# Constant matmuls in TensorE's pauses, a new instruction order and an earlier router transfer in a two-block vision transformer on eight cores

## The edit

- TensorE gets constant matmuls: `keep` multiplies a 128x128 tile of ones by itself into a bank that is free at that place, n times. Twelve run ahead of the first input (EARLY), and 73 in all stand at places named in the order as `keep_<step>_<tile>.<n>` (each digit behind the point is one call with that count). VectorE instead of GpSimd fills the ones, first of all.
- The transfers of the router's weights, ranks and selection stand ahead of those of the rotary tables and the third weight block; ScalarE's step on them (`rready`) stands ahead of the first exponential instead of behind the second.
- The residual's matmuls run by tile (`resid`), ahead of the loop instead of in its third step; the two output sums take banks 0 and 1, and `up` takes banks 2 to 5.
- The third expert's halves are made ahead of the loop (`high2`, `low2`).
- The last layernorm with gains is computed once per tile on VectorE; ScalarE copies its last 64 columns (`dup6`).
- LAG is 9 instead of 8; the share steps stand one place earlier in the loop.
- The order of all four engines is new, mostly by single tiles where it was by pairs. Smaller: the mask table is moved once and repeated on chip, the row scale is signalled separately, the two-share arithmetic has fewer steps, and ScalarE makes one GELU call of one column ahead of the loop.

```diff
-LAG = 8
+LAG = 9
+EARLY = 12
...
     "tensor": """
+        qk0.0 turn1.23 scores0.0 val0.01 turn0.0 scores0.1 qk0.1 turn0.1 quant.0 keep_turn0_0.1 val0.23 scores0.2
+        weight0.01 scores0.3 turn0.2 oturn0.0 weight0.2 oproj0.0 turn0.3 oturn0.12 weight0.3 oproj0.1 oturn0.3 rturn.0
+        oproj0.2 up.0 oproj0.3 rturn.1 keep_oturn0_2.2 up.1 rturn.2 keep_oturn0_3.4 up.2 keep_oturn0_3.94 hturn.0
+        keep_oturn0_3.2 down.0 keep_oturn0_3.4 hturn.1 keep_oturn0_3.2 down.1 rturn.3 keep_up_2.2 up.3 keep_up_2.7
+        turn3.01 proj1.0 hturn.23 keep_up_2.3 down.23 scores1.01 turn3.23 keep_down_2.8 weight1.0 proj1.1 weight1.1
+        oturn1.0 scores1.2 oproj1.0 oturn1.1 scores1.3 oproj1.1 weight1.2 keep_oturn1_0.5 weight1.3 oturn1.2
+        keep_oturn1_0.2 oproj1.2 turn5.01 keep_oturn1_0.2 oturn1.3 proj2.0 oproj1.3 turn5.2 scores2.01 keep_oturn1_2.6
+        turn5.3 turn2.0 proj2.1 turn2.1 weight2.0 scores2.2 weight2.1 scores2.3 turn2.2 oturn2.01 keep_weight2_0.4
+        weight2.2 turn2.3 oproj2.01 weight2.3 oturn2.2 keep_oturn2_0.2 turn6.0 oproj2.2 oturn2.3 turn6.1 logits.0
+        oproj2.3 resid.0 logits.1 keep_oturn2_2.3 resid.1 turn6.2 keep_oturn2_2.1 resid.2 turn6.3 logits.2 resid.3
+        logits.3
...
     "scalar": """
+        qk0_out.0 turn1_out.23 magnitude.0 rready.0 exp0.0 turn0_out.0 exp0.1 qk0_out.1 turn0_out.1 magic.0 high0.0123
...
             sp.dma_start(wo1[:, :, :], t["wo1"]).then_inc(IN["wo1"], 16)
+            for n, dst in (("router", router_in), ("ranks", ranks), ("select", select_in)):
+                sp.dma_start(dst[tuple(slice(None) for _ in dst.shape)], t[n]).then_inc(IN["router"], 16)
             for n, dst in (("rope_q", rope_q), ("rope_k", rope_k), ("allowed", allowed), ("quarter", quarter), ("proj", proj)):
...
-            for n, dst in (("router", router_in), ("ranks", ranks), ("select", select_in)):
-                sp.dma_start(dst[tuple(slice(None) for _ in dst.shape)], t[n]).then_inc(IN["router"], 16)
...
         def _(pe):
 
+            pe.wait_ge(C["ones"], 1)
+            for _ in range(EARLY):
+                nc.tensor.matmul(ps[:, 7, 0:128], ones[:, :], ones[:, :], start=True, stop=True)
...
+            def residual_turned(i):
+
+                pe.wait_ge(RT["hx"], i + 1)
+                if i == 0:
+                    pe.wait_ge(RT["hxz"], 1)
+                    pe.wait_ge(RT["raw"], 1)
+                for c in range(2):
+                    nc.tensor.matmul(ps[:, c, cols(i)], hx[:, i, c * K0:(c + 1) * K0], ident[0:R, 0:R],
+                                     start=(i == 0), stop=False)
+
+            def keep(bank, ready, n):
+
+                pe.wait_ge(*ready)
+                for _ in range(n):
+                    nc.tensor.matmul(ps[:, bank, 0:128], ones[:, :], ones[:, :], start=True, stop=True)
...
-                if j == 0:
-
-                    pe.wait_ge(RT["raw"], 2)
-                if j == 2:
-                    residual_turned()
+                if j in (1, 3):
+
+                    pe.wait_ge(RT["raw"], 2 + j // 3)
...
-            def residual_turned():
-
-                pe.wait_ge(RT["hx"], T)
-                pe.wait_ge(RT["hxz"], 1)
-                pe.wait_ge(RT["raw"], T)
-                for c in range(2):
-                    for i in range(T):
-                        nc.tensor.matmul(ps[:, 4 + c, cols(i)], hx[:, i, c * K0:(c + 1) * K0], ident[0:R, 0:R],
-                                         start=(i == 0), stop=False)
...
+            def last_columns_again(i):
+                act.wait_ge(*after(L6, "y", i))
+                nc.scalar.copy(y[:, i, D:2 * K0], y[:, i, K0:D]).then_inc(RT["dup"], 1)
...
-                parts = ((0, D, 0),) if L == L5 else ((0, D, 0), (K0, D, D))
-                for a, e, at in parts:
-                    nc.vector.scalar_tensor_tensor(y[:, i, at:at + e - a], x1[:, i, a:e], mv[:, i, 0:1], gains[:, g, a:e],
-                                                   ALU.subtract, ALU.mult).then_inc(vector_own, own_v.one())
+                nc.vector.scalar_tensor_tensor(y[:, i, 0:D], x1[:, i, :], mv[:, i, 0:1], gains[:, g, :],
+                                               ALU.subtract, ALU.mult).then_inc(vector_own, own_v.one())
```

More of the change, by code:

```diff
@@ L4 @@
 from contextlib import ExitStack
+from functools import partial
 F32 = mybir.dt.float32
@@ L52 @@
     "tensor": """
[L53 to L57, removed]
@@ L64 @@
[L64 to L67, removed]
+        masks.0 qk0_out.0 softmax0.0 val0_out.0 rparts.0 val0_out.1 softmax0.1 qk0_out.1 mean.0 val0_out.2 ternary.0
@@ new lines @@
+        val0_out.3 softmax0.2 norm0.01 softmax0.3 norm0.2 res0.0 rows.0 scale1.0 int1.0 norm0.3 res0.1 rows.1 scale1.1
+        res0.2 int1.1 rows.2 scale1.2 gated.0 int1.2 root2.0 gated.1 scale2.0 root2.1 res0.3 int2.0 scale2.1 rows.3
+        scale1.3 int2.1 res_f.0 int1.3 gated.2 res_f.1 root2.2 y3.01 gated.3 root2.3 scale2.23 int2.23 proj1_out.0
+        res_f.23 y3.23 weigh1.01 norm1.0 proj1_out.1 norm1.1 res1.0 weigh1.2 x1.0 res1.1 weigh1.3 x1.1 norm1.2 y5.01
+        norm1.3 res1.2 x1.2 y5.2 res1.3 x1.3 softmax2.0 y5.3 softmax2.1 norm2.0 softmax2.2 norm2.1 softmax2.3 norm2.2
@@ L68 @@
+        res2.01 y6.01 norm2.3 low6.0 res2.2 low6.1 res2.3 y6.23 low6.23
     """,
     "scalar": """
[L70 to L73, removed]
@@ new lines @@
+        gate_act.0 rturn_out.1 round1.2 gated.0 gate_act.1 rturn_out.2 gated.1 round2.0 gate_act.2 hturn_out.0 round2.1
+        round1.3 hturn_out.1 rturn_out.3 gated.2 gate_act.3 turn3_out.01 gated.3 round2.23 proj1_out.0 hturn_out.23
+        high1.0 erf1.01 turn3_out.23 high1.123 proj1_out.1 oturn1_out.0 erf1.2 oturn1_out.1 erf1.3 oturn1_out.2
+        turn5_out.01 oturn1_out.3 proj2_out.0 turn5_out.2 exp2.0 turn5_out.3 turn2_out.0 exp2.1 proj2_out.1 turn2_out.1
+        exp2.2 high2.0 turn2_out.2 exp2.3 high2.1 oturn2_out.01 turn2_out.3 high2.23 gelu_set.0 oturn2_out.2 dup6.01
@@ L77 @@
+        high6.0 oturn2_out.3 high6.1 logits_out.01 dup6.2 high6.2 dup6.3 high6.3 logits_out.23
     """,
     "gpsimd": """
-        bias.01 low0.0123 root1.0123 root2.012 rstd3.0 root2.3 rstd3.123 low1.0 keys1.0 low1.123 keys1.1 rstd4.01
-        rstd5.01 rstd4.23 rstd5.23 rstd6.0123
+        bias.01 low0.0123 root1.012 root2.01 root1.3 rstd3.0 root2.2 rstd3.1 root2.3 keys1.0 rstd3.23 low1.0123 keys1.1
+        rstd4.0 rstd5.0 rstd4.1 rstd5.1 rstd4.2 rstd5.2 rstd4.3 rstd5.3 low2.01 hx.0 rstd6.01 low2.23 rstd6.2 hx.1
@@ L81 @@
+        rstd6.3 hx.23 second.0
     """,
@@ L146, in build_program @@
         eps_rms = put(fix, "eps_rms", [R, 1], F32)
+        unread = put(fix, "unread", [R, 1], F32)
         euler = put(fix, "euler", [R, T], F32)
@@ L227, in build_program @@
         wtok = put(r, "wtok", [128, NK, D], F32)
-        mask_in = put(r, "mask_in", [MD, 2 * R + HR], F32)
+        mask_in = put(r, "mask_in", [MD, 3 * R], F32)
         r = [work_at]
@@ L293, in build_program @@
         A0 = signals("attn0", "qk qo ko v vo ones s less exp turn pt pv o ot oto op hb res")
-        F = signals("ffn0", "xn zn var1 rms1 ds1 t1 q1 tr1 q1T up sg z ss2 rms2 ds2 t2 q2 tr2 q2T down res")
+        F = signals("ffn0", "xn zn var1 rms1 qs1 ds1 t1 q1 tr1 q1T up sg z ss2 rms2 qs2 ds2 t2 q2 tr2 q2T down res")
         A1 = signals("attn1", "q k ksw qz ks kt v vo ones s erf pt pv o ot oto op res")
         A2 = signals("attn2", "q k qz kt v vo s less exp turn pt pv o ot oto op res")
-        RT = signals("router", "lo rh rl select hxz hx logits raw k2 ex we weT weTh weTl")
+        RT = signals("router", "dup lo rh rl select hxz hx logits raw k2 ex we weT weTh weTl")
         X = signals("experts", "web up gelu gate gh gl down ends lowB outA outB")
@@ L370, in _ @@
             nc.gpsimd.memset(V[:, :, :, HD:HD + 1], 1.0).then_inc(A0["ones"], 1)
+            pool.wait_ge(IN["x2"], 32)
+            nc.gpsimd.dma_start(bv_t[:, :], t["b_v"].to_broadcast([R, NH * HD])).then_inc(IN["bias"], 16)
             pool.wait_ge(C["fill"], 5)
@@ L439, in residual_sum, with second_share @@
                 nc.gpsimd.tensor_tensor(hx[:, i, 0:D], h[:, i, :], x1[:, i, :], ALU.add).then_inc(RT["hx"], 1)
-            in_turn(ORDER["gpsimd"], {"bias": output_bias, "root1": root_rows, "root2": root_hidden,
+            def second_share(_):
+                pool.wait_ge(RT["k2"], 1)
+                nc.gpsimd.tensor_tensor(pr[:, 1, :], euler[:, :], pr[:, 0, :], ALU.pow).then_inc(RT["ex"], 1)
+            in_turn(ORDER["gpsimd"], {"second": second_share, "bias": output_bias, "root1": root_rows, "root2": root_hidden,
                      "rstd3": of_layer(root_var, L3), "keys1": keys_pool,
-                     "low0": lambda c: expert_low(0, c), "low1": lambda c: expert_low(1, c),
-                     "rstd4": of_layer(root_var, L4), "rstd5": of_layer(root_var, L5), "rstd6": of_layer(root_var, L6)})
-            for i in range(T):
[L447 to L451, removed]
```

(109 more changed lines are left out.)

21 lines of the change are left out of this document (5 added, 16 removed).

## The computation

```python
h = tok(x)                                   # 16x16 patches of 96x96 images, 37 tokens of width 192
h = h + attn0(layernorm(h))                  # 12 heads of 64, causal softmax, biases
h = h + ffn0(layernorm(h))                   # rmsnorm, rows rounded to 8 bits, ternary weights, SiLU gate, 512 hidden
h = h + attn1(layernorm(h))                  # 12 heads of 16, rotary, weights erf(scores) + 1, masked, divided by their sum
x1 = layernorm(h)
x1 = x1 + attn2(layernorm(x1)*g + b)         # 12 heads of 16, softmax
h = h + x1 + moe(layernorm(x1)*g + b)        # 8 experts 192 -> 768 -> 192, exact GELU, softmax of the top 2 router logits
```

## Baseline

| | |
|---|---|
| time, median of 3 runs | 260.59 us (259.75 to 260.6) |
| the profiled execution | 259.05 us; span of the slowest core 257.3 us, of the others 252.6 to 255.6 us |
| busy on the slowest core | PE 222.0 us (86%), DVE 163.3 (63%), ACT 121.3 (47%), POOL 98.4 (38%) |
| mean granted clock, all cores | 0.893 to 0.918 of full speed |
| the chain that ended last | PE 66%, DVE 11%, DMA 8%, the DMA queue's issues 8%, issue 3%, ACT 1%, POOL 1% |
| longest waits of PE | for the first input 6.3 us; for VectorE's `q` 5.3 (3 times), for its `y` of the attention with gains 5.1 (5 times) |

### Its profile

The page is one execution under the profiler, slowest core; times in us unless marked ns, Lnnn a source line. Parts: engine busy times, 40 slices in busy tenths (PEclk is TensorE's granted clock), DMA queues, the critical chain, the costliest instruction groups (busy, mean ns, idle before and its releaser), DMA issues.

```text
span 257.3 us, 4536 instructions; the slowest of 8 cores (252.6 to 257.3 us)
## 1 busy us (share of the span) xinstructions
PE 222.0 (86%) x1698; PEld 195.5 (76%) x1698; DVE 163.3 (63%) x379; ACT 121.3 (47%) x266; POOL 98.4 (38%) x134
## 2 busy tenths in 40 slices
PE   0979995999895269899969999749989999999994
PEld 0869485668872149788768999639979999999993
DVE  0054451468869957556691377784079999998573
ACT  1002632735447454423117664113596786685552
POOL 4275300054214136710360001161588988983000
PEclk9999999599996557999768999955699999999999
DMA  6999999102300000050000000000004651400001
GB/s 135 275 265 326 224 200 311 74 0 71 152 0 0 0 0 3 17 199 3 0 3 0 0 3 3 0 1 1 3 19 195 217 181 62 188 3 0 3 0 35
DMA packets 6701, 20.37 MB, mean 79 GB/s; under 512 B 1335, under 2 KB 3063, under 8 KB 6360
## 3 DMA queue, kind: packets, MB, share of 16 engines
q1 hardware_dynamic: 5864, 18.66, 23.6%
q0 software_dynamic: 384, 0.84, 1.5%
q10 hardware_dynamic: 432, 0.59, 1.0%
HBM read 19.86 MB, written 0.23 MB: 78 GB/s over the span
## 4 chain that ended last, share of the span: by engine, by line
PE 66%; DVE 11%; DMA 8%; SPq 8%; issue 3%; ACT 1%; POOL 1%; DVEq 0%; ACTq 0%
PE ps L728 14%; DMA select_in<-in_select_dram 8%; PE ps L625 5%; PE ps L482 4%; PE ps L483 4%; PE ps L737 3%; SPq L332 3%; PE ps L557 3%; PE ps L738 3%; PE ps L744 3%; PE ps L743 2%; PE ps L686 2%; PE ps L742 2%; PE ps L662 2%; PE ps L573 2%
## 5 line engine op out<-in xcount | busy, mean ns | idle before, releaser
L1343 DVE TENSOR_TENSOR gl<-graw,gh 128x296 fp32r<-128x296 f32 x48 | 40.2, 838 | 7.2 <-ACT gh L986 6.4
L424 POOL TENSOR_TENSOR e1l<-est,e1h 128x768 fp32r<-128x768 f32 x16 | 30.4, 1918 | 35.1 <-ACT e1h L905 35.1
L728 PE MATMUL ps<-xT,e1h 128*128 128x296 f32 x144 | 37.0, 321 | 0.0
L980 ACT ACTIVATE graw<-ps 128x296 f32<-128x296 f32 x48 | 20.1, 418 | 21.4 <-PE ps L728 21.1
L728 PE MATMUL ps<-xT,e1l 128*128 128x296 f32 x96 | 29.3, 315 | 0.0
L728 PEld LDWEIGHTS ps<-xT,e1h 128*128 128x128 f32 x144 | 26.9, 206 | 0.2 <-issue 0.2
L482 PE MATMUL ps<-xf,w 128*128 128x148 f32 x108 | 25.7, 324 | 0.7 <-ACT xf L795 0.7
L376 POOL TENSOR_TENSOR vare<-mv,eps_ln 74x1 f32<-74x1 f32 x20 | 4.2, 209 | 54.9 <-DVE mv L1017 54.6
L483 PE MATMUL ps<-xf,w 128*128 128x148 f32 x108 | 24.8, 315 | 0.0
L1336 DVE TENSOR_TENSOR graw<-graw,ps 128x296 f32<-128x296 f32 x48 | 21.6, 452 | 2.4 <-PE ps L755 2.4
L986 ACT CAST gh<-graw 128x296 fp32r<-128x296 f32 x48 | 20.9, 435 | 2.4 <-DVE graw L1336 1.5
(11 more groups left out here) (191 smaller groups left out, 524.2 us busy)
## 6 DMA issues: line engine op xcount, KB each, us to landing
est<-in_moe_dram SPq DMA_DIRECT2D x8, 768.0 KB, 4.8
est<-in_moe_dram SPq DMA_DIRECT2D x8, 576.0 KB, 5.8
w<-in_w_dram SPq DMA_DIRECT2D x1, 1152.0 KB, 16.7
win_in<-in_win_dram SPq DMA_DIRECT2D x1, 1024.0 KB, 12.0
w<-in_w_dram SPq DMA_DIRECT2D x5, 192.0 KB, 8.0
xp<-in_x_dram SPq DMA_DIRECT2D x3, 296.0 KB, 5.9
wtok<-in_wtok_dram ACTq DMA_DIRECT2D x3, 192.0 KB, 7.5
wo<-in_wo_dram SPq DMA_DIRECT2D x1, 576.0 KB, 16.0
```

The source lines that it names most:

```text
L424: nc.gpsimd.tensor_tensor(e1l[:, c, :], raw, e1h[:, c, :].bitcast(F32), ALU.subtract).then_inc(W["el"], 1)
L728: mm = nc.tensor.matmul(ps[:, j % 4, 0:N], wt, xT[:, k, :], start=(n == 0), stop=(n == 4))
L980: nc.scalar.activation(graw[:, j % RING, :], ps[:, j % 4, 0:N], ACT.Gelu).then_inc(X["gelu"], 1)
L1343: nc.vector.tensor_tensor(gl[:, j % 3, :], graw[:, j % RING, :], gh[:, j % 3, :].bitcast(F32), ALU.subtract).then_inc(X["gl"], 1)
```

## Timing with the edit

New time over old: 0.9637, so faster.

The changed kernel takes 250.12 us, median of five executions (four at 248.4 to 250.4 us, one at 274.2), against 260.6 for the kernel before. A few executions of several kernels here were disturbed like that one and stand in the medians; the ratios leave them out, so the document compares by ratio to the kernel before, measured in the same series, and turns it into time with 260 us. For the whole change it is 0.9637, interval 0.9584 to 0.9690: 250.6 us, 9.4 us less.

What follows compares the result with a forecast made beforehand. TensorE was taken to bound the kernel in the expert loop, its steady 60 us untouched; gains ahead of it and at its start, together 14 to 15 us less about 1 for late constants, take 260.6 to 247 us, between 237 and 259.

Steps and rivals of the forecast that it cites:

- The clock: Pauses ahead of and at the start of the expert loop: constant matmuls keep TensorE's granted clock up, 10 to 11 us.
- the upper bound of 20 us: Busy time times missing clock share: about 3.4 us at 40-56, 6 at 80-104, 4 at 120-144, 7 at 168-192 us.
- constants that run late: Constant matmuls in the pauses that run late: a deduction of about 1 us from the summed gains.
- The router's transfer: It held ScalarE 5.16 us, TensorE about 2.8; moved forward but awaited before the first exponential, it gives 1 to 1.5 us.
- The new wait ahead of the first exponential: The router's transfer is now awaited before the first exponential; counted within that transfer's 1 to 1.5 us.
- The residual out of the loop: Sixteen residual matmuls leave the expert loop's start for pauses: 1.7 us at full clock.
- The shorter last layernorm: One of two copies of the last layernorm's columns goes from VectorE to ScalarE: about 1 us.
- the early third expert and longer lag: The third expert's early halves and the loop's lag lie off the chain: 0.
- The other side: Pauses stay cold, a third of 73 constants delay work by 10 us, 4 us come back: 267 us; slower overall 0.09.

## Afterwards

### Why the forecast of 247 us held, and which of its terms did not

The changed kernel took 250.6 us (ratio 0.9637 of 260), inside the forecast range of 237 to 259 us and on the side that was forecast. Two causes make up the 9.4 us: without the constant matmuls the kernel took 255.3 us, with the router's transfers and step put back 255.2, with neither 260.1, which is the time of the kernel before (ratio 1.0004, interval 0.9963 to 1.0045). So the constants are worth 4.7 us and the router's earlier transfer, net of its new wait, 4.7, each known to some 3 us. The forecast had them at 10 to 11 and 1 to 1.5. That 247 came within 4 us of the time is partly luck: the first was forecast too high and the second too low, and the other terms left no net gain in time.

The traces show where. In medians over the eight cores, with the range behind the first stage, in us:

| kernel | start to the end of the first attention's output projection | from there to the end of the last output projection | from there to the copy behind the loop's last block |
|---|---|---|---|
| before | 75.2 (70.6 to 77.1) | 89.8 | 86.2 |
| the whole change | 69.7 (67.5 to 76.1) | 89.7 | 79.7 |
| without the constants | 68.8 (67.2 to 71.2) | 95.4 | 78.9 |
| router's transfers and step put back | 76.1 (70.8 to 76.8) | 90.0 | 79.7 |
| neither | 74.9 (69.5 to 78.8) | 95.5 | 78.9 |
| residual back in the loop | 69.3 (66.9 to 70.9) | 90.0 | 82.6 |

The router's move acts in the first stage and the constants in the second. The rest of the change wins 7.3 us in the third and, without the constants, loses 5.7 in the second.

- **The clock, forecast at 10 to 11 us: mis-sized, 4.7 net.** That the constants raise the clock was right. Without them the granted clock was back at 0.50 from 80 to 88, 120 to 128 and 160 to 176 us, where the changed kernel had 1.00, 0.85, 1.00 and 0.62. Three things were missed in the upper bound of 20 us, of which the forecast counted half. The loop's start, 7 of the 20, gained nothing from the constants: from the last projection to the loop's end the kernel took 78.9 us without them and 79.7 with them. The stretch from 40 to 56 us, 3.4 of the 20 (2.9 by the forecast's own rule: 5.21 us busy at a clock of 0.82 and 8.00 at 0.75), belonged to the router's transfer: with the constants in and the transfers put back the clock was still 0.86 and 0.71 there. And the constants take room themselves: pieces of 0.49 to 1.83 us stand on the chain that ended last, 4.95 us in sum, where the forecast allowed 1 for constants that run late. The Trainium skill's page "TensorE: Matmul & The Clock Gate" (section "Terms") puts the penalty at the throttled time times the missing share of clock. By that rule the constants would have saved some 16 us (an estimate: a mean clock of 0.897 over 252.6 us on the slowest core without them, 0.958 over 248.6 with them). The runs say 4.7, and the measurement decides. One reason is in the trace without the constants: from 72 to 96 us, where the clock was low, the chain that ended last went through TensorE for only 11.2 of the 24 us.
- **The router's transfer, forecast at 1 to 1.5 us: mis-sized, 4.7 net and 8.4 without its wait.** Before, ScalarE waited 5.16 us for the selection, until 43.2 us, and TensorE 2.8 us with it; then TensorE worked at half clock until 52 us, which the forecast had put to the constants. The transfers alone, moved in the kernel before, gave 4.3 us.
- **The new wait ahead of the first exponential: seen, but too small.** The forecast lowered its term for it by about 1.5 us. With ScalarE's step behind the second exponential and the transfers still early the kernel took 246.8 us, so the wait costs 3.7 us by the ratios. On the slowest core the first exponential started at 34.7 instead of 29.5 us; TensorE stood 4.16 us and its clock fell to half for the next 8 us. Only 1.4 of these 5.2 us are the step's: the second ternary weight landed late there too, so that ScalarE's sums of magnitudes began at 30.5 us instead of 26.3. The Trainium skill's page "TensorE: Matmul & The Clock Gate" (section "HAM oscillation — how this bites in real kernels") says that a wait for data which starves TensorE lets the clock drop, so that the work behind it starts cold; the trace agrees, with 0.59 and 0.77 from 32 to 48 us, against 1.00 and 1.00 once the step was late.
- **The residual out of the loop, forecast at 1.7 us: 0.5 in time, not separable from zero, but 2.8 in the traces.** Put back into the loop, its sixteen passes cost 3.33 us of the chain again and the kernel took 251.0 us. From the last projection to the loop's end it then took 82.6 us instead of 79.7, in medians of the cores, and the two ranges do not touch (82.3 to 82.7, 79.3 to 80.1). The time shows little of this because the slowest core of the changed kernel had lost 5 us more at the start (first attention done at 76.1 us, against 70.9).
- **The shorter last layernorm, about 1 us, and the early third expert and longer lag, forecast at 0: not separated.** All that is neither constants nor router (order, residual, layernorm, early third expert, longer lag) came to 260.1 us. It does shorten the end, from 86.2 to 78.9 us, of which the residual's place is some 2.8; in the middle it costs 5.7 us, and the constants win those back. Which part costs them is open; none was run alone but the residual.
- **The other side**, in which the pauses stay cold, the constants delay real work and the kernel ends at 267 us, did not come: the clock rose in most of the pauses.

### What to carry to other kernels

Value a throttled stretch by the rows in which TensorE itself ends the chain, not by the missing share of clock; fill its pauses with constants only as far as they end before the real operand arrives, and look for them in the chain afterwards. Before calling a part worthless, compare its stage core by core: the slowest core's start hid the residual's 2.8 us. A small transfer that an in-order engine awaits early belongs ahead of the large ones, and the step that awaits it behind the work that feeds the busiest engine: the move of three small transfers was worth as much here as 73 matmuls in the pauses, and three times the 1.5 us it was given, since a held ScalarE also left TensorE waiting and then at half clock.

### What the runs showed of the hardware that was not expected

The column of the granted clock was no evidence at the start of this program. It reads 1.00 for the first 8 us of the changed kernel:

```profile
0.00:8.00 8.00, 6.93 (x35) 6.76 (x36) 0.17 (x1) 1.28 (x1) 7.06 (x17) 1.00 0.71 167
```

but the twelve constants there, the first work of TensorE, run at the lower level:

```profile
1.07 5.33 PE L468 MATMUL ps<-ones 128*128 128x128 f32 x24 [1.07 <-DVE ones L1052]
```

24 passes in 5.33 us are 0.222 us each, where sixteen passes of the same shape took 1.83 us at 103.68 us, 0.114 each: half the speed, 1.2 instead of 2.4 GHz. The Trainium skill ("TensorE: Matmul & The Clock Gate", section "What's actually happening") says that the throttled state is the default and activity releases it; the durations agree, the column does not.

The cores of one program are also not alike: in the changed kernel the same transfers let the first exponential start between 29.9 and 34.7 us over the eight cores, and the spans go from 240.3 to 248.6 us. On two of them TensorE waited 3.00 and 4.16 us for that exponential and then worked at half clock; on the other six it waited at most 2.23 us and the clock stayed at 1.00. These two were the slowest, 246.9 and 248.6 us against 240.3 to 245.3. A wait near the edge of that spread is paid by the slowest core, which is the metric.
